# Chunk 4 of the first layer's attention loaded and computed ahead of the second layer's, with the schedule constants moved

**Profile.** The page is one execution under the profiler, slowest core; times in us unless marked ns, Lnnn a source line. Parts: engine busy times, 40 slices in busy tenths (PEclk is TensorE's granted clock), DMA queues, the critical chain, the costliest instruction groups (busy, mean ns, idle before and its releaser), DMA issues.

```text
span 1065.6 us, 15882 instructions; the slowest of 8 cores (1053.7 to 1065.6 us)
## 1 busy us (share of the span) xinstructions
PE 1014.8 (95%) x5190; PEld 482.2 (45%) x5190; DVE 425.9 (40%) x786; ACT 412.1 (39%) x671; POOL 161.4 (15%) x174
## 2 busy tenths in 40 slices
PE   3779979999999999999999999999999999999997
PEld 1444435445445545444444444444444444444443
DVE  0042737382654647475442144243122324221222
ACT  1454355565655565554242132231312313221111
POOL 3002033342343243201302010000000000000000
PEclk9978999999999999999999999999999999999999
DMA  9949672916151934468899864231212111210001
GB/s 180 179 109 141 118 165 60 199 47 172 41 134 48 207 108 103 116 114 168 195 198 177 158 125 122 72 81 50 48 60 80 40 39 41 79 40 1 1 31 69
DMA packets 121634, 109.58 MB, mean 103 GB/s; under 512 B 79699, under 2 KB 96084, under 8 KB 121556
## 3 DMA queue, kind: packets, MB, share of 16 engines
q1 hardware_dynamic: 99684, 69.23, 25.5%
q0 software_dynamic: 21872, 39.34, 22.0%
HBM read 97.56 MB, written 25.17 MB: 115 GB/s over the span
## 4 chain that ended last, share of the span: by engine, by line
PE 89%; DMA 3%; issue 2%; DVE 2%; ACT 2%; SPq 1%; DVEq 0%; ACTq 0%; POOLq 0%
PE pb L671 31%; PE pb L683 16%; PE pb L587 9%; PE pb L594 5%; PE pb L555 4%; PE pb L619 4%; PE pb L601 3%; PE pb L575 3%; PE pb L458 3%; DMA arena<-xT 3%; PE pb L470 2%; PE pb L418 2%; PE pb L614 1%; PE pb L540 1%; PE pb L550 1%
## 5 line engine op out<-in xcount | busy, mean ns | idle before, releaser
L671 PE MATMUL pb<-arena 128*128 128x512 bf16 x1536 | 332.2, 379 | 0.0
L671 PEld LDWEIGHTS pb<-arena 128*128 128x128 bf16 x1536 | 150.3, 98 | 181.0
L683 PE MATMUL pb<-arena 128*128 128x512 bf16 x768 | 166.4, 379 | 0.0
L1081 DVE SCALAR_TENSOR_TENSOR arena<-pb,arena 128x512 bf16<-128x512 f32 x96 | 65.9, 691 | 223.0 <-PE pb L671 187.4
L820 ACT ACTIVATE arena<-pb 128x512 bf16<-128x512 f32 x96 | 56.4, 597 | 216.4 <-PE pb L671 216.3
L1166 POOL TENSOR_TENSOR arena<-arena 128x512 f32<-128x512 f32 (+3 forms) x100 | 109.9, 1099 | 175.9 <-ACT arena L763 173.0
L587 PE MATMUL pb<-arena 128*128 128x512 bf16 x512 | 120.9, 379 | 4.5 <-DVE arena L854 2.4
L683 PEld LDWEIGHTS pb<-arena 128*128 128x128 bf16 x768 | 75.1, 98 | 90.6
L847 DVE BATCH_NORM_STATS2 st<-arena 128x6 f32<-128x512 f32 x160 | 102.9, 685 | 9.4 <-DVE arena L963 1.9
L763 ACT ACTIVATE arena<-pb 128x512 bf16<-128x512 f32 (+2 forms) x144 | 79.0, 557 | 30.2 <-PE pb L458 24.7
L587 PEld LDWEIGHTS pb<-arena 128*128 128x128 bf16 x512 | 49.6, 98 | 63.5 <-issue 5.7
(11 more groups left out here) (127 smaller groups left out, 912.6 us busy)
## 6 DMA issues: line engine op xcount, KB each, us to landing
arena<-x SPq DMA_DIRECT2D x7, 2048.0 KB, 8.4
arena<-wgu POOLq DMA_DIRECT2D x23, 512.0 KB, 14.0
x2d<-arena SPq DMA_DIRECT2D x32, 256.0 KB, 2.8
y<-arena SPq DMA_DIRECT2D x15, 512.0 KB, 2.9
arena<-xT POOLq DMA_DIRECT2D x7, 1024.0 KB, 29.1
arena<-wdT POOLq DMA_DIRECT2D x3, 2048.0 KB, 33.2
od<-arena SPq DMA_DIRECT2D x32, 128.0 KB
arena<-od SPq DMA_DIRECT2D x16, 256.0 KB
```

What stands on the lines that cost most here:

```text
L671: mm = t.matmul(bank[:], wsb[:, ch, :], x3T[q % 2][:, ch, :], start=(ch == 0), stop=(ch == 7))
L683: mm = t.matmul(bank[:], hs[h][:, 128 * j:128 * (j + 1)], wd_blk[h // 8][:, h % 8, 512 * half:512 * (half + 1)], start=(h == 0), stop=(h = ...
L1081: v.scalar_tensor_tensor(hs[h], pb[2 * (h % 4) + 1][:], INV127, hs[h], OP.mult, OP.mult).then_inc(hs_sb, 1)
```

**Starting point.**

| what | value |
|---|---|
| time, median of 3 runs | 1070.87 us (1066.4 to 1072.9) |
| profiled execution, its own time | 1067.14 us |
| its span, slowest core (core 4) | 1065.6 us |
| spans of the 8 cores | 1053.7 to 1065.6 us |
| TensorE (PE) busy | 1014.8 us, 95% of the span |
| VectorE (DVE), ScalarE (ACT), GpSimd (POOL) busy | 425.9, 412.1, 161.4 us |
| mean granted TensorE clock of the cores | 0.987 to 0.994 |
| HBM read, written | 97.56 MB, 25.17 MB |

**Reference program.**

```python
# layer 0
Q, K, V = x @ Wq, x @ Wk, x @ Wv                        # 1024 -> 128
attn = softmax(causal(Q @ K.T * 128 ** -0.5))
x = layernorm(x + (attn @ V) @ Wo)
gates = softmax(top2(x[:, 0, :] @ Wr.T))                # of 8 experts, rank 64, per batch item
x = layernorm(x + (x + sum_e gates[e] * (x @ A[e].T) @ Bw[e].T))
# layer 1: retention, 0.99 ** (t - s) for s <= t
Q, K, V = x @ W_Q, x @ W_K, x @ W_V                     # 1024 -> 1024
out = ((Q @ K.T) * D) @ V                               # D[t, s] = 0.99 ** (t - s), else 0
x = layernorm(x + swapaxes(out, -2, -1).reshape(B, T, C))
gate, up = x @ w_gate.T / 127, x @ w_up.T / 127         # int weights, 1024 -> 3072
x = layernorm(x + (silu(gate) * up) @ w_down.T / 127)
```

**Change tried.** The diff moves GpSimd's load of input chunk 2 ahead of the output projection's weights, and the load of input chunk 4 ahead of all weights of the second layer, behind a wait for chunk 0's V projection in place of chunk 2's. The four half loads of W_Q and W_K now stand together, and the two gathers of the chosen experts' rows (`a_s`, `b_s`) come behind all four. Chunk 5's load waits for chunk 1's V projection in place of chunk 3's. The attention of chunk 4, 20 steps, goes from places 91 to 124 to places 51 to 77, beside the products M; chunks 5 to 7 begin at 115, 156 and 204 in place of 125, 158 and 200. The first chunk's output projection, norms and gates and the products M come 4 to 10 places earlier where they move far, and other pieces move by one or a few places. No instruction is added or left out.

```diff
--- before.py
+++ after.py
@@ -33,12 +33,12 @@
 
 
 R0 = 96
-B_EARLY = (0, 7, 32, 50)
-D_EARLY = (5, 10, 44, 57)
-B_LATE = (-5, 29, 62, 104)
-D_LATE = (28, 62, 102, 152)
-P_EARLY = (1, 2, 7, 10, 24, 32, 42, 45, 47)
-P_LATE = (-14, -12, -5, 15, 21, 24, 52, 53, 59, 92, 93, 98)
+B_EARLY = (1, 6, 26, 46)
+D_EARLY = (4, 18, 42, 52)
+B_LATE = (-45, 19, 60, 108)
+D_LATE = (-19, 56, 94, 150)
+P_EARLY = (0, 1, 2, 13, 26, 27, 39, 40, 46)
+P_LATE = (-53, -50, -46, 2, 7, 13, 51, 55, 61, 92, 94, 100)
 BEGIN = B_EARLY + tuple(R0 + i for i in B_LATE)
 DONE = D_EARLY + tuple(R0 + i for i in D_LATE)
 PLACED = P_EARLY + tuple(R0 + i for i in P_LATE)
@@ -85,23 +85,23 @@
 
 
 
-WO = (-42, -41, -38, -37, -36, -35, -33, -32)
+WO = (-42, -41, -39, -37, -36, -35, -33, -32)
 LN1 = -31
-MID = -21
-BS = (-20, -19, -18, -17, -12, -12, -11, -10)
-LN2 = (-14, -8)
-LN3 = (-27, -21, -15, -12)
+MID = -22
+BS = (-20, -19, -17, -16, -12, -12, -11, -10)
+LN2 = (-14, -9)
+LN3 = (-26, -20, -16, -13)
 LN3_0 = tuple(NP + i for i in LN3)
-LN3_H = ((14, 22), (4, 14), (7, 19))
-WO_0 = (32, 32, 34, 35, 36, 38, 38, 41)
-LN1_0 = (38, 45)
-X1_0 = 52
-GATES = 46
+LN3_H = ((12, 23), (7, 12), (15, 21))
+WO_0 = (22, 26, 26, 28, 30, 33, 37, 39)
+LN1_0 = (32, 44)
+X1_0 = 48
+GATES = 40
 MID_0 = 54
-BS_0 = (55, 56, 56, 67, 73, 73, 75, 78)
-LN2_0 = (70, 82)
-X2_0 = (89, 93)
-M_AT = (50, 51, 53, 54, 55, 56, 57, 59, 60, 68, 72, 73, 74, 75, 78, 81)
+BS_0 = (55, 56, 59, 68, 70, 71, 75, 77)
+LN2_0 = (69, 84)
+X2_0 = (92, 93)
+M_AT = (46, 47, 49, 51, 52, 53, 55, 56, 59, 65, 69, 70, 71, 72, 76, 80)
 
 
 def base(w):
@@ -1122,24 +1122,25 @@
                    allow_small_or_imprecise_dtypes=True).then_inc(io_cst, 1)
             g.wait_ge(ld_xf[0], 16)
             load_x(1)
+            load_x(2)
             cast(wo_s, wo, ld_wo)
             g.dma_start(out=x0_all, in_=x[0:512, :].rearrange("(j p) f -> p j f", j=4)).then_inc(ld_row0, 16)
             cast(wr_s[:], wr, ld_wr)
-            load_x(2)
             load_x(3)
+            m_ring.wait_filled(g, ("v", 0))
+            load_x(4)
             cast(wqT_s[:, :, lo], cols(wqT[:, lo]), ld_wqT[0])
             cast(wkT_s[:, :, lo], cols(wkT[:, lo]), ld_wkT[0])
+            cast(wkT_s[:, :, hi], cols(wkT[:, hi]), ld_wkT[1])
+            cast(wqT_s[:, :, hi], cols(wqT[:, hi]), ld_wqT[1])
             g.wait_ge(idx_sb, 2)
             for dst, src, done in ((a_s, a_n, ld_a), (b_s, b_n, ld_b)):
                 g.indirect_dma_start(out=dst, out_offset=None, in_=src[:, :],
                                      in_offset=bass.IndirectOffsetOnAxis(ap=eidx[:, 0:1], axis=0),
                                      ).then_inc(done, 16)
-            cast(wkT_s[:, :, hi], cols(wkT[:, hi]), ld_wkT[1])
-            cast(wqT_s[:, :, hi], cols(wqT[:, hi]), ld_wqT[1])
             cast(wv1_s, cols(wv1), ld_wv1)
-            for w in (4, 5):
-                m_ring.wait_filled(g, ("v", w - 2))
-                load_x(w)
+            m_ring.wait_filled(g, ("v", 1))
+            load_x(5)
             for p in range(NP):
                 for w in (6, 7):
                     if p == PROJ[w - 2][2] + 2:
```

**Forecast.** TensorE was taken to bound the kernel, busy 1014.8 of 1065.6 us on the slowest core. The sum was 1070.9 - 2.5 (net idle time) - 5 (clock) = 1063.4 us, range 1054 to 1074.

**Outcome.** New time over old: 1.0082, so slower.

The changed kernel took 1079.92 us (median of 6) against 1071.88 us before (median of 6): a ratio of 1.0082, 95% interval 1.0056 to 1.0108. It is slower, by 8 us.

The account below looks back on a forecast made before the run.

Parts of the forecast that it names:

- fill idle time from 60 to 90 us: Chunk 4's 20 steps and projections, waiting on nothing of chunk 0's norm chain, fill about 5 of PE's 7.1 us idle.
- win clock there: From 70 to 90 us the clock was 0.66 and 0.84; a PE with fewer gaps may regain 5 us.
- the stretch that it left: From 120 to 165 us, without the few attention steps covering part of chunk 0's x2 chain: 2 to 3 us more idle.
- the way to the other side: Uncovered chain, 130 to 155 us: 6 us more idle, 5 us clock; first stretch gains 3; about 1079 us; slower over 1%: 0.12.
- the filled DMA hole: DMA share 0.07 from 60 to 70 us gets filled; gives nothing by itself, as no product M waited long for weights.

**Why the prediction was wrong.**

The forecast was 1063.4 us, faster by 7 us; the kernel came out at 1079.9 us, slower by 8. The forecast let chunk 4's attention fill idle time from 60 to 90 us and win clock there, and charged 2 to 3 us for the stretch that it left; the first did not happen, and the second cost more.

**The main cause.** Chunk 4's three projections (some 5.7 us of PE work) and the first 7 of its 20 attention steps used to stand among chunk 1's output projection and the copies of chunk 0's x2, a stretch in which VectorE sets the pace for much of the time. The change put all of them elsewhere and left PE waiting there at a low clock. With the steps alone put to places 77 to 115, so that some 12 of them stand in that stretch again, in a kernel that had the change but for the later chunks' output-projection, mid and norm places, the time fell from 1077.36 to 1070.19 us on the same chip: 7.2 us, from 1.0050 to 0.9993 of the kernel before. By the profiles of these two, 4.0 us of the gain lie in that stretch, 1.9 us in the products M where the steps had stood, and 1.7 us in the stretch up to chunk 2's mid product, while 2.2 us are lost behind it. With the steps at 77 to 115 and all else of the change kept, the kernel took 1.0010 of before by the medians, on another chip, where the change has 1.0082. What the moved projections alone are worth no run shows.

**Where the steps would land.** I had them and their projections fill 5 of the 7.1 us that PE idled from 60 to 90 us. I read the gap by its time and the steps by their place, and never laid the one on the other. The gap belongs to places below 52: chunk 3's steps, the gates and chunk 0's norm. On core 5 of the changed kernel chunk 3 ends at 101.8 us (only chunks 0 to 3 have the row sums of L478). The scores run ahead of the products with V: chunk 4's first score is the line at 99.25 us, its first product with V that at 104.04 us, and its last steps are issued at 131 us (the timeline of PE):

```profile
63.27 1.89 PE L418 MATMUL pb<-arena 128*128 128x512 bf16 x8
67.28 0.35 PE L520 MATMUL pb<-lrow,arena 1*128 1x4 f32 x2 [2.12 <-DVE lrow L921]
...
69.36 1.89 PE L418 MATMUL pb<-arena 128*128 128x512 bf16 x8
...
99.25 0.38 PE L458 MATMUL pb<-arena 128*128 128x512 bf16 x1
...
101.62 0.17 PE L478 MATMUL pb<-ones_b,arena 128*128 128x1 bf16 x1
...
104.04 0.38 PE L470 MATMUL pb<-arena 128*128 128x512 bf16 x1
```

Two of chunk 4's three projections did land in the gap (L418 at 63.27 and 69.36 us). But a small product of the gates (L520), whose place moved from 50 to 44, waited for nothing before and now waits 2.12 us for VectorE, and the idle time from 60 to 90 us stayed at 6.9 us. From 100 to 120 us, where the steps began, the kernel before had PE busy for 19.98 of 20 us. They were taken from a stretch with gaps and put into one without, and there they brought waits of their own: from chunk 0's mid product to the last product M PE idled 1.9 us, 0.1 before, as means of the cores.

**The size of what they left behind.** I expected 2 to 3 us more idle time from 120 to 165 us. From the last product M to chunk 1's mid product PE idles 8.4 us in place of 7.2, only 1.2 more. The larger part was the clock, which this step left out: a loss of 5.5 us in place of 1.3 as the mean of the cores, and 4.1 in place of 1.2 if only the time in which PE was busy is counted. I had named idle time and clock together as the way to the other side, with about 1079 us. That is near the time measured, partly by luck: it put 6 us on the idle time and left out both the loss behind chunk 2's mid product and the one in the products M. And I had left it outside my range, which ended at 1074 us.

**The clock from 60 to 90 us.** I counted 5 us back because a fuller PE may keep the full level. As the idle time stayed, little came: up to chunk 0's mid product it was 31.8 us before and after, and the clock loss went from 6.0 to 4.4 us, as means of the cores. I took the 5 us from core 4, which lost 11.9 us there before where core 0 lost 3.4. That spread of the cores the change did not remove; the changed kernel's cores span 1069.2 to 1082.4 us.

The windows of core 0 of the changed kernel show how the clock follows the gap:

```profile
125.00:130.00 5.00, 4.26 (x24) 1.95 (x22) 2.51 (x5) 2.44 (x6) 2.92 (x4) 1.00 0.14 52
130.00:135.00 5.00, 3.32 (x19) 1.89 (x19) 3.60 (x9) 0.54 (x3) 0.24 (x1) 1.00 0.02 5
135.00:140.00 5.00, 1.80 (x4) 0.30 (x3) 4.79 (x9) 2.37 (x2) 0.00 (x0) 0.64 0.15 54
140.00:145.00 5.00, 3.86 (x30) 2.60 (x30) 4.79 (x9) 1.97 (x4) 0.00 (x0) 0.68 0.14 52
145.00:150.00 5.00, 2.10 (x9) 0.87 (x10) 2.79 (x9) 2.88 (x5) 0.00 (x0) 0.66 0.00 0
150.00:155.00 5.00, 5.00 (x17) 1.93 (x16) 0.00 (x0) 3.46 (x5) 0.00 (x0) 0.65 0.56 107
155.00:160.00 5.00, 5.00 (x25) 2.27 (x24) 0.00 (x0) 1.77 (x4) 0.00 (x0) 1.00 0.98 227
```

VectorE is busy 4.79 of 5 us in each of the two stretches from 135 to 145 us while PE waits for it, never longer than 1.7 us at a time. The clock has fallen by then: 0.64 to 0.68 from 135 to 155 us is a mixture of its two levels, 0.50 and 1.00. In the last of these stretches PE is busy throughout, still at 0.65. The Trainium skill, TensorE: Matmul & The Clock Gate, in its part on the HAM clock gate, says that "the default state is throttled, and activity releases the throttle"; this trace agrees, with 0.65 in the full stretch at 150 us and 1.00 in the next.

**What I left out.** From chunk 2's mid product to the feed-forward stage the loss (idle time and clock) rose from 2.3 to 9.0 us in the profiled pair; I had looked at the first 220 us only. With the later chunks' output-projection, mid and norm places back as before it was 5.1 us and the ratio 1.0050, against 1.0082 with them moved. The intervals of these two ratios overlap, and the same places with chunk 4's steps at 77 to 115 lost 7.3 us there, so it isn't settled how much of it is theirs.

**The loads.** That the filled DMA hole gives nothing held. That the new order costs nothing by itself did not: with the old constants and the new order of the loads the kernel took 1.0036 of before (1.0013 to 1.0058), with PE waiting up to 6.2 us for the experts' rows that now queue behind all four weight halves, and on one core 8.4 us for a half of W_K. In the changed kernel no wait for the experts' rows is listed, and those for W_K are 1.6 us or less. And the change's parts don't add up: with the attention places alone back as before the kernel took 1088.27 us against 1079.29, by the medians no better than the change, though the projections and the steps stood in their old stretch. Why it gained so little there stays open.

**What to carry to other kernels.**

Independent work in an in-order program is worth the gap that it stands in. Before moving it, find in the timeline which instructions stand on both sides of the gap that it is to fill and of the gap that it leaves, by their place in the program and not by their time. Price the gap left with the clock too: here 1.2 us more idle time came with about 3 us more lost to the clock while PE was busy (4.2 with the idle time counted in). A schedule tuned as a whole can't be judged, or taken back, by one group of constants.

**What the runs showed of the hardware that I had not expected.**

The clock fell without a long gap: on core 0 of the changed kernel it was at 0.64 from 135 to 140 us, where PE was busy 1.80 of 5 us but had waited no longer than 1.7 us at a time. The clock loss outlasted the gap: eight matmuls of 128x512 took 3.48 us at 152.57 us on core 5, right behind a wait of 2.67 us, where the usual eight take 1.89 us, so the first dense work after a thin stretch pays part of its price. Whether it does can differ by core: in the kernel before, behind waits of 2.4 to 2.5 us, the same eight took 1.89 us on two cores and 3.33 to 3.46 us on six. And cores of one launch fall differently: with the same program the changed kernel's cores had mean clocks of 0.982 to 0.991 and spans 13.2 us apart, which one core's profile can't tell from an effect of the change.
